# Products of constants on TensorE in the two filling steps of a pipelined attention

### Which function is being tuned?

```python
x = x + _L0_xattn_ref(_layernorm(x), ctx_1024, ctx_1024, mask, ...)   # 8 units (batches)
x = x + _L0_ffn_ref(_layernorm(x), ...)
x = x + _L1_xattn_ref(_layernorm(x), ctx_1024, ctx_1024, ...)
x = x + _L1_ffn_ref(_layernorm(x), ...)                               # 8 batches x 4 experts = 32 units
# an attention:
scores = jnp.einsum('bhqd,bhkd->bhqk', Q, K) * scale
scores = jnp.where(mask[:, None, None, :], -jnp.inf, scores)
attn = jax.nn.softmax(scores, axis=-1)
out = jnp.einsum('bhqk,bhkd->bhqd', attn, V)
```

### Which lines change?

For `u < 0`, in steps in which `by_query` has a unit, PE computes in each place of `by_key` a product of 64 rows of the bf16 identity with themselves, read twice, to 128 x 256 of `ps_sc`. It uses the half of the partitions that `by_key` would use in this slot, waits for no semaphore and signals none, and nothing reads what it writes. That is 32 products in each of the steps `u = -2` and `u = -1`, in both attentions: 128 in all.

```diff
+                def idle_product(s, hl):
+
+                    low = ROWS * side(s)
+                    pe.matmul(t.ps_sc[:, s % 2, hl * S:(hl + 1) * S], t.ident_b[low:low + ROWS, :],
+                              t.ident_b[low:low + ROWS, :].unsqueeze(1).to_broadcast([ROWS, KT, P]),
+                              start=True, stop=True)
...
                     for n in range(GRP):
                         if unit_valid(u):
                             by_key(s, n)
+                        elif u < 0 and unit_valid(u + 2):
+                            idle_product(s, n)
                         if unit_valid(u + 2):
                             by_query(2 * s + n // 2, n % 2)
```

### What did one profiled run look like?

How to read it: one execution, slowest core, us unless ns; L and a number is a source line. 1 busy time by engine, 2 the same in 40 slices (tenths; PEclk the granted TensorE clock), 3 DMA queues, 4 the chain that set the end, 5 groups by cost and what they waited for, 6 DMA issues and landing times.

```text
span 938.8 us, 20281 instructions
## 1 busy us (share of the span) xinstructions
PE 731.9 (78%) x7105; PEld 369.0 (39%) x7105; DVE 682.6 (73%) x1413; ACT 515.1 (55%) x647; POOL 243.3 (26%) x220
## 2 busy tenths in 40 slices
PE   3499999675046105883699999999999999999997
PEld 3234444232044004661234444444444444444443
DVE  7678885378976063886478888888888888888861
ACT  3216777426604032444217777777777677777675
POOL 3423310000324000334332332332232233233200
PEclk9658999878557556996559999999999999999998
DMA  6122210000003892000212221221212212222200
GB/s 175 40 64 68 56 54 3 1 0 0 0 1 40 95 112 35 4 3 1 64 51 59 68 63 53 71 56 52 74 52 60 66 54 59 65 61 56 71 3 6
DMA packets 82267, 44.98 MB, mean 48 GB/s; under 512 B 11432, under 2 KB 79592, under 8 KB 82218
## 3 DMA queue, kind: packets, MB, share of 16 engines
q1 hardware_dynamic: 82218, 44.33, 20.6%
HBM read 4.30 MB, written 1.25 MB: 6 GB/s over the span
## 4 chain that ended last, share of the span: by engine, by line
PE 36%; DVE 8%; issue 5%; ACT 2%; SPq 1%; DVEq 0%; DMA 0%; POOL 0%; ACTq 0%
PE ps_av L833 12%; PE ps_sc L802 8%; DVE row_max L936 6%; PE ps_mx L817 3%; PE ps_pj L769 3%; PE ps_pj L790 2%; PE ps_pj L781 2%; ACT attn_av L875 2%; PE ps_pj L791 2%; PE ps_pj L761 1%; DVE attn_o L956 1%; PE ps_pj L770 1%; DVE rden L954 1%; SPq L1027 1%; PE ps_pj L754 1%
## 5 line engine op out<-in xcount | busy, mean ns | idle before, releaser
L936 DVE TENSOR_REDUCE row_max<-ps_mx 128x2 f32<-128x512 f32 x640 | 407.9, 683 | 87.3 <-PE ps_mx L817 82.7
L924 ACT ACTIVATE prob<-ps_sc 128x1024 f32<-128x1024 f32 x320 | 328.1, 1025 | 150.5 <-PE ps_sc L802 148.6
L817 PE MATMUL ps_mx<-region 62*128 62x256 bf16 x1280 | 227.4, 288 | 13.4 <-DVE row_max L936 10.9
L833 PE MATMUL ps_av<-prob,v_aug 128*32 128x256 f32 x2560 | 205.8, 393 | 11.5 <-ACT attn_av L875 10.1
L802 PE MATMUL ps_sc<-region 64*128 64x256 bf16 x1280 | 205.6, 275 | 0.0
L802 PEld LDWEIGHTS ps_sc<-region 64*128 64x128 bf16 x1280 | 96.4, 94 | 138.0 <-issue 100.5
L1008 POOL TENSOR_TENSOR unit_work<-unit_work,zero_col 128x512 bf16<-128x512 f32 x40 | 41.6, 1040 | 371.4 <-ACT unit_work L905 371.4
L817 PEld LDWEIGHTS ps_mx<-region 62*128 62x128 bf16 x1280 | 87.2, 96 | 59.9 <-DVE row_max L936 44.0
L833 PEld LDWEIGHTS ps_av<-prob,v_aug 128*32 128x32 f32 x2560 | 51.4, 108 | 71.1 <-issue 49.0
L1713 DVE TENSOR_TENSOR prob<-ps_mx,region 128x384 f32<-128x384 f32 x64 | 33.8, 552 | 28.4 <-PE ps_mx L1597 20.9
L1010 POOL TENSOR_TENSOR unit_work<-unit_work 128x512 f32<-128x512 f32 x40 | 47.3, 1184 | 3.1
(11 more groups left out here) (257 smaller groups left out, 978.5 us busy)
## 6 DMA issues: line engine op xcount, KB each, us to landing
region<-unit_work SPq DMA_DIRECT2D x480, 64.0 KB
region<-unit_work SPq DMA_DIRECT2D x12, 512.0 KB, 13.8
region<-max_split SPq DMA_DIRECT2D x80, 8.0 KB
out<-x_normed SPq DMA_DIRECT2D x8, 128.0 KB, 1.8
region<-ctx_tok_T SPq DMA_DIRECT2D x24, 8.0 KB
prob<-in_L_ffn_wq SPq DMA_DIRECT2D x1, 256.0 KB, 3.1
prob<-in_L_ffn_wk SPq DMA_DIRECT2D x1, 256.0 KB, 3.9
wv_T<-in_L_ffn_wv SPq DMA_DIRECT2D x1, 256.0 KB, 4.2
```

What stands on the lines that cost most here:

```text
L817: mm = pe.matmul(t.ps_mx[:, half % 2, hl * S:(hl + 1) * S], t.qs[low:low + MAX_ROW, columns(j2, at + qt * P, P)], t.ks[low:low + MAX_ROW, ...
L833: mm = pe.matmul(t.ps_av[hl * QUAD:(hl + 1) * QUAD, g // 2 * S:(g // 2 + 1) * S], v_aug, t.prob[:, s % 4, hl * S:(hl + 1) * S], start=(odd ...
L924: act.activation(t.prob[:, s % 4, :], t.ps_sc[:, s % 2, :], ACT.Exp).then_inc(prob, 1)
L936: v.tensor_reduce(t.mx[:, j % 2, o, 2 * pair:2 * pair + 2, qt], t.ps_mx[:, half % 2, :].rearrange("p (h k) -> p h k", h=2), AX_X, ALU.max) ...
```

### How fast was the old version?

| what | value |
|---|---|
| time, median of 3 runs | 944.25 us (941.45 to 945.15) |
| the profiled execution: its own time | 940.6 us |
| its span | 938.8 us |
| mean granted TensorE clock | 0.860 of full |
| PE matmul busy | 731.9 us (78%) |
| DVE busy | 682.6 us (73%) |
| ACT busy | 515.1 us (55%) |
| POOL busy | 243.3 us (26%) |
| L936 `row_max` on DVE | x640, 683 ns each |
| L802 `by_key` on PE | x1280, 275 ns each |
| L817 `by_query` on PE | x1280, 288 ns each |
| first attention: `by_query` from, `by_key` from | 42.5 us, 69.5 us |

### Faster or slower?

New time over old: 0.9952, so close to no change.

| | kernel before | changed kernel |
|---|---|---|
| time, median of 10 runs | 943.24 us (941.45 to 945.15) | 939.78 us (935.96 to 940.34) |
| ratio | | 0.9952, 95% interval 0.9939 to 0.9966 |
| profiled execution: its own time, span | 940.6 us, 938.8 us | 939.8 us, 938.0 us |
| mean granted TensorE clock | 0.860 | 0.871 |

The change makes the kernel faster by 0.5%: 4.5 us by the ratio (3.2 to 5.8 by its interval).

A forecast was written before the change was run, and what follows sets the result against it. VectorE was taken to pace the filling except beside projections, with PE's 0.50 clock slowing the first unit. Per attention 2.3 us there plus 0.6 us in the filling, twice 2.9 us, 5.8 us saved: 938.5 us, range 934.5 to 945.

The forecast's parts named there:

- VectorE sets the pace in the filling except beside the projections: Filling steps: eight VectorE reductions take 5.46 us where PE has only by-query scores; beside projections VectorE is busy 2.58 of 4 us.
- the added products ride along almost free: Filling: added products overlap by-query products on the opposite half of the rows, at almost no cost.
- that way to slower: Filling: without overlap, four products take 0.88 us against 0.68, 0.20 us on each of 64 reductions: 957 us; slower 0.07.
- the clock rises at the end of a filling step: Filling: projections together with full-array products should raise the clock at the end of one of the filling steps.
- both halves of the array at work: Supposed condition for the clock's rise, seen before only after by-key joined by-query products and products with V; no size given.
- The rival that pauses of PE keep the clock low: Filling: added products overlap by-query and fill none of PE's pauses, so the change does nothing: 944 us; no chance of its own.
- The first unit's term: Start of first unit: 15 of 49 matmuls lost per 4 us over 7 us at clock 0.50; 2.3 us saved per attention.
- The filling's term: Second filling step: part of the 1.4 us in which VectorE starves beside projections is saved, 0.6 us per attention.
- The sum: Both attentions: twice 2.9 us, 5.8 us saved, giving 938.5 us.
- the forecast's border of 0.5%: Whole kernel: line between faster by over 0.5%, chance 0.48, and within 0.5%, chance 0.45.

### Why was the prediction nearly right in the time, and wrong in two of its terms?

**The main cause.** The filling is the two pipeline steps ahead of the first unit, in which PE has only by-query products (scores of which VectorE takes row maxima) and projections; the by-key products, the scores that ScalarE exponentiates, begin with the first unit. The added products raise TensorE's granted clock from 0.50 to 1.00 inside the filling and at the start of the first unit, and PE and through it VectorE get on faster there. Two traces of each kernel give 602.8 and 602.9 us for the two attentions before, 598.6 and 598.9 after. With the products left in the last filling step alone, 2.0 us of these 4.1 stay, all behind the fillings; with the products in the first step alone, 1.2 us stay, and the expert filling, 1.5 us shorter, is the only part that gains; with 16 instead of 256 columns each, 0.7 us. The expert filling took 27.1 us at a mean granted clock of 0.50, 26.2 at 0.57, 25.6 at 0.64, and 25.3 and 25.4 at 0.71.

**That VectorE sets the pace in the filling except beside the projections: right.** In a window of the changed kernel's filling at clock 1.00 VectorE was busy 3.97 of 4 us, against 2.05 to 2.80 in windows of the kernel before with projections at 0.50.

**That the added products ride along almost free: right, and shown from both sides.** They start with the by-query products and cost no time: with them on opposite halves of the rows no filling was longer than 27.1 us. Put on the same half of the rows, where they follow one another, they made the two fillings 6.8 and 6.7 us longer and the kernel 10.6 us slower (8.3 to 13.0). The prediction had named that way to slower at 13 us, by 0.20 us on each of 64 reductions; measured were 0.16 us on each and 13.5 us in the two fillings, so the 0.16 us make up 10 of them only. It did not come about in the change itself because the halves do overlap.

**That the clock rises at the end of a filling step, behind the projections: right.** In both traces of the changed kernel it rose behind the projections of each filling step, in the expert attention three times in all. With the products in the last step alone both fillings stayed at a mean of 0.50 and the rise came just behind the first by-key product: 0.97 and 0.91 over the 7 us behind it. What the prediction left out is that the clock also falls again while only by-query and added products run: from 60 to 64 us it is at 0.50. Its reason, both halves of the array at work, is supported but not alone enough: the 16-column products came with rises too, and with the products in the first step alone the clock rose once in a filling step without any. The rival that pauses of PE keep the clock low is not borne out: with both products on one half, PE's busy row stood at 4.00 of 4 us and the clock at 0.50. The Trainium skill ("TensorE: Matmul & The Clock Gate", What's actually happening) states that the throttled clock is the default and that activity releases it. The traces agree in so far as the fillings of the kernel before stayed at 0.50 in both traces and those of the changed kernel did not, 0.57 and 0.56 in the first attention and 0.71 twice in the expert one; the run with both products on one half, busy throughout at 0.50, shows that the busy row alone does not tell when the clock rises.

**The first unit's term, 2.3 us an attention: over-sized; it measured 1.3 in the first attention and 0.7 in the expert one.** It came from 34 matmuls in 4 us at 0.50 against 49 at 1.00, as if PE alone set the pace of the first unit. At the high clock VectorE does. The first 7 us from the first by-key product, of the kernel before and of the changed one (first attention, then the expert one; window, us, then busy us of PE, its weight loads, DVE, ACT and POOL, PEclk, DMA share, GB/s):
```profile
69.49:76.49 7.00, 6.77 (x54) 2.17 (x56) 5.56 (x11) 3.20 (x5) 4.39 (x4) 0.53 0.21 58
488.02:495.02 7.00, 6.59 (x60) 2.05 (x60) 6.31 (x12) 3.79 (x5) 4.39 (x4) 0.68 0.23 60
...
68.83:75.83 7.00, 5.84 (x68) 2.05 (x64) 6.78 (x13) 4.38 (x5) 4.39 (x4) 1.00 0.20 53
488.85:495.85 7.00, 5.84 (x68) 2.04 (x64) 6.78 (x13) 4.58 (x6) 4.39 (x4) 1.00 0.22 60
```
VectorE gets through 1.22 us more work in the first attention and 0.47 in the expert one, and is then busy 6.78 of 7 us, so there is little more to gain. PE, busy 5.84 us, now waits for the reductions, 0.55 us before one by-query product. Cut by products: from the first by-key product to the next projection for V (L781) the first attention took 9.6 us before and 8.5 after, the expert one 9.1 and 8.5. The estimate also took 7 us at 0.50 for both attentions; in the expert one the clock of before was up sooner, at a mean of 0.68 over these 7 us.

**The filling's term, 0.6 us an attention: over-sized in the first attention and under-sized in the expert one.** It measured 0.3 us in the first and 1.75 in the expert one, where the clock was up three times on the way to the first unit. The estimate had taken one rise, at the end of a filling step, for both attentions. More of the filling at the high clock goes with a shorter one, but at a mean clock of 0.57 the first attention's filling gained 0.4 us and the expert one's, in the run with 16 columns, 0.9; why the same clock brings more there was not tested.

**The sum.** Predicted twice 2.9 us, 5.8 us; measured 2.0 us behind the fillings and 2.1 us within them, 4.1 us. The two errors have opposite signs, which is luck. So is part of the nearness of the time, 938.5 us against 939.8 measured: the forecast starts from 944.25 us, the median of three runs, and ten runs of the kernel before gave 943.24. The measured gain, 0.48% with an interval of 0.34 to 0.61%, leaves open on which side of the forecast's border of 0.5% it lies.

### What carries over to other kernels?

Where a pipeline fills at a low TensorE clock, the price is in the filling and in the start of the first unit behind it. Read it from the stretch between two named instructions, and look how much room the next engine has: a count of matmuls per window says 15 of 49 lost, and VectorE, which sets the pace at the high clock, had room for 1.2 of 7 us. Work that nobody reads can pay, if it runs beside the useful work on the other half of the rows: here it gained 4 us in the attentions, and the same work on the same half cost 10.6. When spans and times disagree, cut both traces by stage before explaining either.

### What did the runs show of the hardware that was not expected?

**An unchanged stage takes one of two times.** In the feed-forward layer GpSimd multiplies two tensors of 128 x 2048 (L1238) while VectorE combines another two (L1302), started 0.3 us apart. The instructions by line (count, min/median/max ns, first and last start), of the kernel before:
```profile
L1238 POOL TENSOR_TENSOR region<-region x1: 9139/9139/9139, 255.3 to 255.3; 128x2048 f32<-128x2048 f32 x1
L1302 DVE SCALAR_TENSOR_TENSOR region<-region x2: 2285/2286/2287, 255.6 to 257.8; 128x2048 f32<-128x2048 f32 x2
```
and of its second trace:
```profile
L1238 POOL TENSOR_TENSOR region<-region x1: 4722/4722/4722, 256.7 to 256.7; 128x2048 f32<-128x2048 f32 x1
L1302 DVE SCALAR_TENSOR_TENSOR region<-region x2: 2279/4430/6581, 256.9 to 263.4; 128x2048 f32<-128x2048 f32 x2
```
Either GpSimd takes 9.14 us and each of VectorE's two 2.28, or GpSimd takes 4.72 and VectorE's first 6.58: one waits for the other, and the middle of the layer is 4.2 us longer when VectorE waits (51.6 against 47.4 us). Of the eight traces three have the first outcome and five the second, both among those of the kernel before. The Trainium skill ("SBUF — State Buffer", Who interferes with whom) states that an instruction of VectorE with two SBUF inputs contends with one of GpSimd that reads SBUF, and that the shared ports are an exclusive lock. The traces agree: the longer of each pair is longer by about the other side's work (4.42 and 4.30 us). The same section of the Trainium skill states that the order of issue decides who blocks. The starts in the profile do not bear that out: GpSimd's is the earlier by 0.3 us in all eight traces, and in three of them it is GpSimd that waits. Issue itself is not seen in the trace.

**A busy PE at a low clock.** With the added products on the same half of the rows, PE was busy 4.00 of 4 us in windows of the filling and the clock stayed at 0.50 up to the first unit. With the two kinds on opposite halves it rose, with PE busy 3.4 to 4.0 of 4 us in the windows up to each rise.
